# Five score banks and paired P times V behind the last row maxima of an attention kernel, with the row scales issued earlier on GpSimd

## The diff under test

Score tiles from `WIDE_FROM` = 976 on go round five banks, the three old ones and two of the maxima's; P times V of these tiles is issued for two units at a time, four and three units behind. The projections and transposes keep to the other two banks, and four of them have another place. GpSimd computes the scales of chunks 0 to 2 before it starts the sums of group 30. ScalarE copies the sums of group 30 out behind the seventh tile of group 31 where it was the third. The first two of four expansion blocks of the second feed-forward step stand ahead of the last four P times V units.

```diff
+WIDE_FROM = (2 * (UNITS - LEAD) + 3) // 4 * 4
+WIDE = 5
+WIDE_OUT_AT = 6
-LATE = {(NG - 2, 23): ("O", 0), (NG - 2, 27): ("O", 1), (NG - 2, 31): ("O", 2),
-        (NG - 1, 7): ("F", 0), (NG - 1, 15): ("F", 1), (NG - 1, 23): ("F", 2)}
+LATE = {(NG - 2, 19): ("O", 0), (NG - 2, 23): ("O", 1), (NG - 2, 31): ("O", 2),
+        (NG - 1, 11): ("F", 0), (NG - 1, 15): ("F", 1), (NG - 1, 23): ("F", 2)}
...
         def o_tiles(c):
-            return late_tiles(A0 + c if c < NC - 1 else FC)
+            return late_tiles(A0 + c % 2 if c < NC - 1 else FC)
         def f_tiles(c):
-            return late_tiles((A0 + 3, A0, A0 + 1, FC + 1)[c])
+            return late_tiles((A0 + 1, A0, A0 + 1, FC + 1)[c])
+        def exp_bank(n):
+            if n < WIDE_FROM:
+                return EXP[n % C_EXP]
+            i = (n - WIDE_FROM) % WIDE
+            return EXP[(WIDE_FROM + i) % C_EXP] if i < C_EXP else A0 + i - 1
...
             for i in range(NG):                       # GpSimd
+                if i == NG - 1:
+                    for c in range(NC - 1):
+                        ln_scale(2, c, c)
                 if i:
                     sums(i - 1)
...
             for c in range(NC - 1):
-                ln_scale(2, c, c)
                 residual(1, c)
...
-                    if g and k == OUT_AT:             # ScalarE
+                    if g and k == (OUT_AT if g * B_STEP < WIDE_FROM else WIDE_OUT_AT):
                         take_out(g - 1)
...
-                if n >= C_EXP:                        # TensorE, exp_mm
+                if n >= WIDE_FROM + WIDE:
+                    pe.wait_ge(p_ready, n - WIDE + 1 + C_EXP)
+                elif n >= WIDE_FROM + C_EXP:
+                    pe.wait_ge(a_free, UNITS)
+                elif n >= C_EXP:
                     pe.wait_ge(p_ready, n + 1)
...
                         pe.wait_ge(a_free, UNITS)     # late("O", c)
+                        if c >= 2:
+                            pe.wait_ge(x1_ready, NC + C_TWO + c - 1)
...
-                    if k % 2 and n // 2 >= PV_LAG:
-                        pv_tile(n // 2 - PV_LAG)
+                    if n < WIDE_FROM:
+                        if k % 2 and n // 2 >= PV_LAG:
+                            pv_tile(n // 2 - PV_LAG)
+                    elif k % 4 == 1 and n > WIDE_FROM + 1:
+                        pv_tile(n // 2 - PV_LAG - 2)
+                        pv_tile(n // 2 - PV_LAG - 1)
                     if (g, k) in LATE:
                         late(*LATE[g, k])
-            for n in range(NG * NT - PV_LAG, NG * NT):
+            pe.wait_ge(taken, NC - 1)
+            expand_block(1, 0, 0)
+            expand_block(1, 0, 1)
+            for n in range(NG * NT - PV_LAG - 2, NG * NT):
                 pv_tile(n)
-            pe.wait_ge(taken, NC - 1)
-            expand(1, 0)
             pe.wait_ge(p_ready, NG * B_STEP + C_EXP)
+            expand_block(1, 0, 2)
+            expand_block(1, 0, 3)
```

More of the change, by code:

```diff
@@ L882, in exp_tile @@
                     act.wait_ge(pv_done, n // 2 + 1)
-                a.activation(ring[:, n % PRING, :], ps[:, EXP[n % C_EXP], :], ACT.Exp, scale=SCALE).then_inc(p_ready, 1)
+                a.activation(ring[:, n % PRING, :], ps[:, exp_bank(n), :], ACT.Exp, scale=SCALE).then_inc(p_ready, 1)
             def take_out(g):
@@ L1059, in exp_mm @@
                         pe.wait_ge(m_in[x][j], (c + 1) * 16 * ROW_DMAS)
-                if n >= C_EXP:
+                if n >= WIDE_FROM + WIDE:
[3 more added lines that the diff above has]
+                elif n >= C_EXP:
                     pe.wait_ge(p_ready, n + 1)
-                t.matmul(ps[:, EXP[n % C_EXP], :], KT[rows, j, kt * P:(kt + 1) * P], QT[rows, j, c * CS:(c + 1) * CS],
+                t.matmul(ps[:, exp_bank(n), :], KT[rows, j, kt * P:(kt + 1) * P], QT[rows, j, c * CS:(c + 1) * CS],
                          start=True, stop=True).then_inc(b_ready, 1)
```

## The program it belongs to

```python
def ffn(x, W_fc, ln_w, ln_b, W_proj):          # absmean: weights to -1, 0, 1
    h = jnp.einsum('btd,hd->bth', x, absmean(W_fc))       # hidden size 512
    h = layernorm(jax.nn.gelu(h, approximate=False), ln_w, ln_b)
    return jnp.einsum('bth,dh->btd', h, absmean(W_proj))

x = x + 0.5 * ffn(_layernorm(x), ...)
x = x + attn(_layernorm(x), ...)   # 16 heads of 8, rotary q and k, softmax(q k / sqrt(8)) v, then wo
x = x + 0.5 * ffn(_layernorm(x), ...)
```

## The kernel as it stood

| What | Value |
|---|---|
| median of 3 runs | 816.57 us (816.46 to 821.61) |
| the profiled execution's own time | 818.14 us |
| its span in the profile | 816.3 us |
| VectorE, TensorE, ScalarE, GpSimd busy, share of the span | 92%, 91%, 76%, 29% |
| mean granted clock of TensorE | 0.939 |
| TensorE, VectorE, ScalarE busy from 730 to 740 us | 10.00, 5.45, 7.04 us |
| the same from 740 to 750 us, granted clock 0.69 | 6.06, 5.42, 4.38 us |
| the same from 750 to 760 us, granted clock 0.97 | 10.00, 2.89, 8.80 us |

### Profiler output for the unedited kernel

One profiled execution on the slowest core, in us unless ns is written; L12 is line 12 of the kernel. 1 busy time (PEld: TensorE's weight loads), 2 busy tenths in 40 slices (PEclk: granted clock), 3 DMA queues, 4 the chain that ended last, 5 costly groups with the idle time before them and its releaser, 6 DMA issues.

```text
span 816.3 us, 17968 instructions
## 1 busy us (share of the span) xinstructions
PE 743.4 (91%) x6952; PEld 263.8 (32%) x6953; DVE 751.1 (92%) x977; ACT 622.2 (76%) x1144; POOL 239.5 (29%) x498
## 2 busy tenths in 40 slices
PE   4876668999999999899999999999999899998992
PEld 2663542222222222222222222222222222233572
DVE  6889989999999999999999999999999999975583
ACT  1222762599999999799999997999999799995620
POOL 2634520132222322232232223223222232324121
PEclk9997875699999999899999999999999899998987
DMA  4000000000000000000000000000000000000000
GB/s 110 1 1 1 0 1 0 1 5 6 4 6 5 8 6 6 5 5 5 6 5 5 6 6 5 5 5 8 6 4 6 5 5 6 5 6 4 4 27 26
DMA packets 17905, 6.73 MB, mean 8 GB/s; under 512 B 11424, under 2 KB 17184, under 8 KB 17824
## 3 DMA queue, kind: packets, MB, share of 16 engines
q1 hardware_dynamic: 7280, 3.77, 1.7%
q0 software_dynamic: 8192, 1.19, 1.0%
q10 hardware_dynamic: 2352, 0.66, 0.4%
HBM read 2.23 MB, written 1.05 MB: 4 GB/s over the span
## 4 chain that ended last, share of the span: by engine, by line
DVE 64%; PE 21%; issue 8%; POOL 3%; ACT 1%; DMA 1%; DVEq 1%; POOLq 0%; SPq 0%; ACTq 0%
DVE mh L707 56%; PE ps L1075 8%; PE ps L1062 5%; PE ps L1047 3%; PE ps L917 1%; PE ps L979 1%; DVE terms L731 1%; PE ps L1022 1%; DMA X<-in_L_attn_x_dram 1%; DVE ring L658 1%; POOL XB L340 1%; DVE X L668 1%; DVE terms L663 1%; DVE top L715 1%; ACT QT L869 1%
## 5 line engine op out<-in xcount | busy, mean ns | idle before, releaser
L883 ACT ACTIVATE ring<-ps 128x512 f32<-128x512 f32 x1024 | 551.3, 599 | 63.9 <-PE ps L1062 46.0
L707 DVE TENSOR_REDUCE mh<-ps 128x2 f32<-128x1024 f32 x512 | 585.1, 1213 | 8.2 <-PE ps L1047 8.0
L1075 PE MATMUL ps<-ring,Vx 128*32 128x256 f32 x4096 | 332.3, 397 | 0.2
L1047 PE MATMUL ps<-KT,QT 48*128 48x512 bf16 x1024 | 211.6, 397 | 11.9 <-DVE mh L707 11.9
L1062 PE MATMUL ps<-QT,KT 51*128 51x512 bf16 x1024 | 216.3, 392 | 0.9
L430 POOL DMA_DIRECT2D terms<-outT x128 | 65.5, 519 | 248.0 <-ACT outT L891 230.3
L1075 PEld LDWEIGHTS ps<-ring,Vx 128*32 128x32 f32 x4096 | 81.2, 108 | 162.2 <-ACT ring L883 141.0
L1062 PEld LDWEIGHTS ps<-QT,KT 51*128 51x128 bf16 x1024 | 53.3, 93 | 225.2 <-ACT ring L883 205.5
L419 POOL DMA_DIRECT2D QT<-mrow x128 | 72.3, 570 | 40.8 <-DVE mrow L724 40.1
L1047 PEld LDWEIGHTS ps<-KT,QT 48*128 48x128 bf16 x1024 | 50.2, 94 | 61.3 <-DVE mh L707 25.5
L407 POOL TENSOR_TENSOR mp<-zeros,top 128x8 bf16<-128x8 f32 x32 | 6.3, 197 | 171.6 <-DVE top L715 171.6
(11 more groups left out here) (108 smaller groups left out, 368.3 us busy)
## 6 DMA issues: line engine op xcount, KB each, us to landing
QT<-mrow SPq DMA_DIRECT2D x128, 0.8 KB
QT<-mrow POOLq DMA_DIRECT2D x128, 0.8 KB, 1.7
terms<-outT SPq DMA_DIRECT2D x128, 8.0 KB
terms<-outT POOLq DMA_DIRECT2D x128, 8.0 KB, 1.6
out_dram<-X SPq DMA_DIRECT2D x4, 256.0 KB, 2.3
wfc_n<-in_L_ffn_W_fc_dram SPq DMA_DIRECT2D x1, 256.0 KB, 3.4
wpj_n<-in_L_ffn_W_proj_dram SPq DMA_DIRECT2D x1, 256.0 KB, 3.8
rope<-rope_tables ACTq DMA_DIRECT2D x1, 128.0 KB, 5.6
```

Source lines behind the costliest of these rows:

```text
L707: v.tensor_reduce(mh[:, n // A_STEP % 2, :, q, kb], ps[:, bank:bank + 2, :], AX.X, ALU.max)\
L883: a.activation(ring[:, n % PRING, :], ps[:, EXP[n % C_EXP], :], ACT.Exp, scale=SCALE).then_inc(p_ready, 1)
L1047: mm = t.matmul(ps[:, A0 + 2 * (n % 2) + h, :], QT[rows, j, at:at + P], KT[rows, j, kb * CS:(kb + 1) * CS], start=True, stop=True)
L1075: mm = t.matmul(ps[r:r + 32, PO, 0:QH], Vx[:, kt, col:col + 32], ring[:, (2 * n + h) % PRING, half * QH:(half + 1) * QH], start=(kt == 0), ...
```

## Timing with the edit

Run time went down by 1.0%.

The changed kernel takes 807.93 us (median of 20 executions, 807.07 to 815.9) against 816.62 us of the kernel before (20 executions): a ratio of 0.9897, with a 95% interval of 0.9877 to 0.9917, so about 8.4 us less (8.7 by the two medians). The profiled execution took 809.66 us, its span is 807.8 us.

What follows compares the result with a forecast made beforehand. The prediction took ScalarE's exponentials, and whatever keeps TensorE from giving it scores, as the bound. Its terms, 8.0 - 1.7 - 0.8 + 0.8 = 6.3 us gained, led to 810.3 us, range 806.0 to 814.5.

Steps and rivals of the forecast that it cites:

- the gain of 6.3: From score tile 976 on, the predicted total saving in us: 8.0 - 1.7 - 0.8 + 0.8.
- 2.5 us that were not lost: In the last 48 score tiles, two deductions: 1.7 us for TensorE as limit, 0.8 for bursts waiting for a copy.
- the early blocks: Two of eight expansion blocks ahead of the last products: 1.8 us off the later run, last sums delayed; counted +0.8.
- the larger of its two waits: Group 31's first transpose waits 3.82 us for rows whose scale GpSimd computes behind group 30's sums; ScalarE idles 5.05.
- the transpose standing four tiles later: At group 31's first transpose: together with scaling ahead of the sums, it should remove the 3.82 us wait.
- 8.0 us of ScalarE's waits: In the last 48 score tiles, the most to be saved: the transpose's wait and most bubbles at the output projections.
- TensorE becomes the limit and keeps 1.7: In the last 48 score tiles, TensorE's 26.4 us of work against ScalarE's 24.7 holds back 1.7 us.
- 0.8 for bursts that wait for the copy of group 30's sums: Near the start of group 31, P times V bursts held up by that copy were to cost 0.8 us.
- the prediction's own sum for TensorE: TensorE's work in the last 48 score tiles: 24 x (0.32 + 0.57) + 3 x 1.09 + 3 x 0.59 = 26.4 us.
- The way to end slower: Double bursts of 1.14 us starve ScalarE 0.57 in each of 11, 6.3; last sums 1.8 late; about 818 us.

## Review

### Why the prediction was right, and where its terms were wrong

The forecast was 810.3 us in a range of 806.0 to 814.5; measured were 807.93 us, against 816.62 before. The way was right, the gain of 6.3 too small: 8.4 by the ratio, 7.5 where the change itself acts. So the time fell by just over 1%, which had been given 0.28; the interval, 0.8 to 1.2%, does not settle on which side of 1% it lies. That the sum came within some 2 us of the gain is in part luck: it took off 2.5 us that were not lost and left 0.3 of saved waits out, it was 1.9 too hopeful about the early blocks, and 1.0 came in a stretch that it does not speak of.

**The main cause is the order on GpSimd.** Before, the three row scales of the last feed-forward step stood behind GpSimd's wait for the sums of group 30 and its four transfers of them, and the first transpose, in the midst of the last score tiles, waited 3.82 us for rows scaled by them; ScalarE had no scores for 5.05 us, and TensorE's clock fell to its lower level (a granted clock of 0.50 from 744 to 750 us). The kernel before with the scales moved ahead and nothing else gains 5.5 of the 7.5 us to the first update of the output (4.6 us in the whole time, 0.9944 with an interval of 0.9917 to 0.9970). With everything but this move the kernel gains 1.2 us, and the whole time cannot be told from the time before (0.9988, 0.9964 to 1.0012). That step of the prediction, the larger of its two waits, was right in mechanism and near in size (5.05 us). The prediction also counted on the transpose standing four tiles later; the scales alone removed the wait without that.

**The step that failed is what TensorE and the bursts were to take back.** The prediction set 8.0 us of ScalarE's waits against "TensorE becomes the limit and keeps 1.7" and 0.8 for bursts that wait for the copy of group 30's sums. The changed trace shows ScalarE waiting 1.4 us for scores in all, where before it waited 9.7: the gain is 8.3, and the last exponential comes 8.6 us earlier (at 746.62 + 6.97 - 720.28 = 33.31 us after the copy of group 29's sums, against 758.20 + 4.03 - 720.33 = 41.90). TensorE's work was priced at 0.89 us for two score tiles and one unit of P times V, from the time of single units; in pairs it is 0.77. With 0.77 the prediction's own sum for TensorE, 24 turns with three projections and three transposes, is an estimated 23.5 us instead of 26.4, less than the 24.7 of ScalarE's exponentials, so that TensorE is not the limit. With five banks and single units (their lag and the place of the copy as in the kernel before) the copy of the last sums comes 1.15 us later than with pairs, so the pairing is worth some 1.15 of the 1.7. The bursts did wait for the copy of group 30's sums, once and for 0.85 us, but ScalarE still had score tiles in its banks, did seven in a row and did not stop. The 8.0 itself left out smaller waits of before, which came to 1.7.

**The early expansion blocks were counted at +0.8 and cost 1.1.** The prediction knew both sides of moving two of eight blocks ahead of the last P times V: TensorE's shorter row later, and the later sums. It gave more to the first. With the blocks put back behind P times V, and all else as in the change, the copy of the last sums comes 1.41 us earlier, the first update 1.10 and the end 1.07. The sums set the order there: copy, transfers, reciprocal, then VectorE's work on the output.

**The way to end slower did not come, but part of it shows with a smaller ring.** It had pairs of P times V starve ScalarE by 0.57 us in each of 11 bursts, 6.3 us in all. With five banks ScalarE waits 1.4 us in all. With three, and all else of the change, it waits 13 times, 4.1 us, and the first update comes 4.0 us later than in the change and 2.0 later than with the scales alone, though still 3.5 earlier than before. So the pairs go with the wider ring here; single units with three banks at the new places were not run, so what the pairs by themselves lose with three banks is not shown. The Trainium skill (Perfetto Trace Analysis, section Optimizing Tensor Performance) says that independent groups of matmuls should rotate through different banks of PSUM, so that the reading of one overlaps the next group's matmuls. Every kernel here has such a rotation, so no run shows what it is worth; the 4.0 us lie between a rotation through three banks and one through five.

**The rest is the clock at the end, and what decides it is not settled.** Between 7.5 us at the first update and 8.5 at the end of the two profiled spans lies 1.0 us in code that did not change. Before, TensorE's clock stands at its lower level for 6.8 us there, in the change for 3.4, and the stretch takes 35.9 and 34.9 us. In all eight traces its length goes with that time: 35.8 or 35.9 us with 6.8 us low, 34.9 with 3.4, and 34.0 with the scales alone, where the clock did not fall. So the 1.0 us goes with the time at the lower level. The removed wait does not explain it: the change with the scales back behind the sums has the wait and 34.9 us, and the change with three banks has no such wait and 35.8. Most kernels were traced once; what decides how long the clock stays low is open.

The parts to the first update, then: 5.5 for the scales alone, 3.1 more for five banks with pairs and the new places of projections and transposes (54.64 us with the scales alone against 51.53 with the blocks behind), and 1.1 lost to the early blocks. Of the 3.1 the pairs are some 1.1 (53.76 us with single units against 52.63); the banks and the places were not separated.

### What to carry to other kernels

On an engine that looks idle (GpSimd, 29%), read the order of its program: a short step, here a scale of about 1.3 us, behind a wait that it does not need can hold up the busiest engines. Bursts and buffers belong together: here pairs gained about 1.1 us with a ring of five banks, and with three the pairs, the new places and the early blocks together lost 2.0 against the scales alone; so look whether the ring holds the tiles that a burst delays. And work that is moved into a pause of one engine must not stand ahead of the result on which another chain waits.

### What the runs showed of the hardware that was not expected

- A second unit of P times V right behind the first costs less: 16 matmuls took 1.00 us from start to start (733.70 to 734.70) where 8 took 0.57, and four score tiles in a row 0.54 where two took 0.32.
- In the same code, behind a pause of TensorE of the same length (1.38 to 1.42 us), TensorE's clock fell to its lower level for 6.8 us in three traces, for 3.4 us in four, and not at all with the scales alone; 3.4 us at the lower level went with some 0.9 us more time.
- The stages ahead of the attention, the same in all eight kernels, ended within a span of 4.5 us (first copy of sums at 171.5 to 176.0 us); whole times told less here than marks inside the trace, which repeated within 0.01 us in two executions of the change.
